# Rotary angles computed directly behind the row index, first queries rotated and transposed earlier, squares summed in another way

## What was changed

VectorE computes the angles right after the index instead of between weight and token splits, and ScalarE takes sine and cosine after the second weight tile. The first queries are multiplied, rotated and transposed before the third row product. Their eight squares with accumulation become one Square over 512 columns on ScalarE and one reduction on VectorE; the same for the third key tile. ScalarE makes the high part of the queries, the positions and the copy of the second queries before the third row copy; its Exp table is loaded earlier. The fillers after the last row product go.

```diff
@@ GpSimd
-            query_factor(0, 1)
+            sines(0)
             sines(1)
             key_sines(0)
-            sines(0)
+            query_factor(0, 1)
             key_factor(0, 2)
             key_sines(1)
             key_factor(1, 3)
+            mask_of(0)
             key_factor(2, 4)
-            mask_of(0)
@@ ScalarE
+            def query_squares(t):
+                act.wait_ge(q_out, t + 1)
+                nc.scalar.activation(sq[:], qrow[t][:], ACT.Square).then_inc(q_squares, 1)
+            def key_squares(t):
+                act.wait_ge(row_out, t + 1)
+                act.wait_ge(k_sums, G * (t - 1))
+                nc.scalar.activation(sqk[t % 2][:], kvrow[:, t, 0:NKV], ACT.Square).then_inc(k_squares, 1)
...
+            for k in range(KD // 2):
+                kv_weights_high(k)
+            trigonometry()
+            kv_weights_high(KD // 2)
             token_high(0)
             kv_weights_high(KD - 1)
             queries_out(0)
-            query_sums(0, range(H // 2))
+            query_squares(0)
             token_high(1)
-            query_sums(0, range(H // 2, H))
+            nc.scalar.activation(warm[:, 1:2], half_pi[:], ACT.Exp)
             raw_rows(0)
             token_high(2)
-            act.wait_ge(angles, 1)
-            nc.scalar.activation(trig[:, 0], dist[:], ACT.Sin, bias=half_pi[:], scale=-1.0).then_inc(trig_ready, 1)
-            nc.scalar.activation(trig[:, 1], ang[:], ACT.Sin).then_inc(trig_ready, 1)
-            nc.scalar.activation(warm[:, 1:2], half_pi[:], ACT.Exp)
             key_sums(0)
             raw_rows(1)
             token_high(3)
+            query_high(0)
             key_sums(1)
+            positions_before()
+            queries_out(1)
             raw_rows(2)
-            key_sums(2)
-            positions_before()
-            query_high(0)
-            queries_out(1)
+            key_squares(2)
@@ VectorE, behind the index: the angles in one run, then
+            for k in range(KD - 1):
+                weights_low(k)
+            token_low(0)
+            weights_low(KD - 1)
...
+            def query_sums(t):
+                dve.wait_ge(q_squares, 1)
+                nc.vector.tensor_reduce(ms[:, KT + t, :], sq[:].rearrange("p (h d) -> p h d", h=H), AX.X, ALU.add).then_inc(q_sums, 1)
...
-            token_low(2)
-            cosines(1)
-            key_cosines(0)
             cosines(0)
             query_product(qm1, "C", cos_ready, qm1_ready)
+            query_product(qm2, "S", sin_ready, qm2_ready)
+            cosines(1)
+            token_low(1)
+            rotate_queries()
+            query_sums(0)
+            token_low(2)
+            key_cosines(0)
             rotate_keys(0)
-            query_product(qm2, "S", sin_ready, qm2_ready)
             key_cosines(1)
-            rotate_queries()
             token_low(3)
             scale_keys(0)
             rotate_keys(1)
             keep_old_keys(0)
+            query_low(0)
+            turn_scales(0)
+            scale_keys(1)
+            keep_old_keys(1)
             key_cosines(2)
             key_sines(2)
-            scale_keys(1)
+            key_sums(2)
             rotate_keys(2)
-            keep_old_keys(1)
             scale_keys(2)
-            query_low(0)
-            turn_scales(0)
@@ TensorE
             transpose_tokens(3)
+            transpose_queries(0)
             project_rows(2)
-            transpose_queries(0)
+            transpose_keys(0)
             project_rows(3, range(2))
-            transpose_keys(0)
             project_rows(3, range(2, 3))
             transpose_keys(1)
             ...
             transpose_keys(2)
             project_rows(3, range(3, KD))
-            keep_busy(pt_bank[1], 2)
```

More of the change, by code:

```diff
@@ L218, in build @@
         q_ready, kv_ready, xgT_ready, xgh, xgl = [sem(n) for n in ("q_ready", "kv_ready", "xgT_ready", "xgh", "xgl")]
+        q_squares, k_squares, k_reduced = sem("q_squares"), sem("k_squares"), sem("k_reduced")
         q_out, q_sums, q_rstd, qm1_ready, qm1_pool, qm2_ready, qr_ready, qr_pool = [
@@ L368, in key_sines @@
                 pool.wait_ge(row_out, t + 1)
-                pool.wait_ge(sin_ready, 1)
+                pool.wait_ge(sin_ready, 2)
                 if t >= 2:
@@ L375, in key_factor @@
             def key_factor(t, step):
-                pool.wait_ge(k_sums, G * (t + 1))
+                pool.wait_ge(*((k_reduced, 1) if t == 2 else (k_sums, G * min(t + 1, 3))))
                 factor(t, G, step, k_rstd)
@@ L390, in query_factor @@
             def query_factor(t, step):
-                pool.wait_ge(q_sums, H * (t + 1))
+                pool.wait_ge(q_sums, H * t + 1)
                 factor(KT + t, H, step, q_rstd)
-            query_factor(0, 1)
             pool.wait_ge(trig_ready, 2)
@@ L471, in kv_weights_high @@
                 nc.scalar.activation(wkvs[0][:, k, :], wkv_raw[:, k, :], ACT.Copy).then_inc(wkvh, 1)
-            for k in range(KD - 1):
-                kv_weights_high(k)
             def queries_out(t):
@@ L482, in query_sums @@
                 act.wait_ge(q_out, t + 1)
-                if t == 1:
-                    act.wait_ge(q_sums, H)
+                act.wait_ge(q_sums, 1)
                 for h in heads:
@@ L487, in query_sums, with trigonometry @@
                     nc.scalar.activation(sq[:, at], qrow[t][:, at], ACT.Square, accum_out=ms[:, KT + t, h:h + 1]).then_inc(q_sums, 1)
+            def query_squares(t):
[5 more added lines that the diff above has]
+                nc.scalar.activation(sqk[t % 2][:], kvrow[:, t, 0:NKV], ACT.Square).then_inc(k_squares, 1)
+            def trigonometry():
+                act.wait_ge(angles, 1)
+                nc.scalar.activation(trig[:, 0], dist[:], ACT.Sin, bias=half_pi[:], scale=-1.0).then_inc(trig_ready, 1)
+                nc.scalar.activation(trig[:, 1], ang[:], ACT.Sin).then_inc(trig_ready, 1)
             def token_high(t):
@@ L755, in _ @@
             dve.wait_ge(cst_in, 16)
-            weights_low(0)
+            nc.vector.tensor_scalar(sc_qk[:, 0, :], cst[:, C_QS:C_QS + HD], 1.0, SCALE, ALU.add, ALU.mult).then_inc(qk_scales, 1)
             until(batch)
@@ L759, in _ @@
                                                  gb_f[:].unsqueeze(2).to_broadcast([P, KT, B]), ALU.is_equal))
[L760 to L765, removed]
@@ L766, in _ @@
             nc.vector.tensor_scalar(sc_qk[:, 1, :], cst[:, C_KS:C_KS + HD], 1.0, None, ALU.add).then_inc(qk_scales, 1)
             until(batch)
[L768 to L785, removed]
+            after(nc.vector.tensor_tensor(gsel[:], gsel[:], iin[:, C_KVA:C_KVA + B].unsqueeze(1).to_broadcast([P, KT, B]), ALU.mult))
@@ new lines, in _ @@
+            after(nc.vector.tensor_reduce(kvg[:], gsel[:], AX.X, ALU.add))
+            after(nc.vector.tensor_tensor(pos_f[:, TT:NA], kvg[:], gt_i[:], ALU.add))
+            after(nc.vector.tensor_tensor(ang[:], pos_f[:].unsqueeze(2).to_broadcast([P, NA, HALF]),
+                                          cst[:, C_INV:C_INV + HALF].unsqueeze(1).to_broadcast([P, NA, HALF]), ALU.mult))
+            after(nc.vector.tensor_scalar(turns[:], ang[:], 1.0 / TWO_PI, RND, ALU.mult, ALU.add))
+            after(nc.vector.tensor_scalar(turns[:], turns[:], RND, None, ALU.subtract))
@@ L786, in _ @@
+            for part in two_pi_parts():
+                after(nc.vector.scalar_tensor_tensor(out=ang[:], in0=turns[:], scalar=-part, in1=ang[:], op0=ALU.mult, op1=ALU.add))
             after(nc.vector.tensor_scalar(ang[:], ang[:], 3.1415925, -3.1415925, ALU.min, ALU.max))
             nc.vector.scalar_tensor_tensor(out=dist[:], in0=ang[:], scalar=-1.0, in1=ang[:], op0=ALU.mult, op1=ALU.max).then_inc(angles, 1)
+            for k in range(KD - 1):
+                weights_low(k)
+            token_low(0)
@@ L801, in query_product @@
                 dve.wait_ge(q_out, 1)
-                dve.wait_ge(ready, 2)
+                dve.wait_ge(ready, 1)
                 nc.vector.tensor_tensor(dst[0][:].rearrange("p (h d) -> p h d", h=H), q_bank[0][:].rearrange("p (h d) -> p h d", h=H),
@@ L808, in rotate_queries @@
                 dve.wait_ge(qm2_ready, 1)
-                dve.wait_ge(q_sums, H)
+                dve.wait_ge(q_squares, 1)
                 rotate(qrow[0][:], qm1[0][:], qm2[0][:], H, qr_ready)
@@ L819, in key_cosines @@
                     dve.wait_ge(kr_ready, 2 * (t - 1))
-                dve.wait_ge(cos_ready, 1)
+                dve.wait_ge(cos_ready, 2)
                 nc.vector.tensor_tensor(heads(km1[t % 2][:]), heads(kv_bank[t][:, 0:NKV]), rope["C"][:, TT + t:TT + t + 1, :].to_broadcast([P, G, HD]),
@@ L870, in turn_scales, with key_sums @@
                 nc.vector.tensor_scalar(turned[:, t, :], rstd[:, KT + t, :], -1.0, None, ALU.mult).then_inc(scales_turned, 1)
-            token_low(2)
-            cosines(1)
-            key_cosines(0)
+            def query_sums(t):
+                dve.wait_ge(q_squares, 1)
```

(12 more changed lines are left out.)

## The program it belongs to

```python
def cond(x):                       # paged attention, window 256, 8 query heads on 4 key heads of 64
    q, k, v = x @ Wq.T, x @ Wk.T, x @ Wv.T
    q = rope(rms(q, q_norm_scale), pos); k = rope(rms(k, k_norm_scale), pos)
    # rms: x * rsqrt(mean(x*x over 64) + 1e-6) * (1 + scale); rope: angle = pos * inv, cos and sin
    k_blocks = k_blocks.at[blk, :, off, :].set(k); v_blocks = v_blocks.at[blk, :, off, :].set(v)
    p = softmax(mask(q @ k_all.T / 16))
    return (p @ v_all) @ Wo.T
def ffn(x1):                       # 4-bit weights of 512x2048 and 2048x512, with scales and low-rank parts
    return relu(x1 @ w_up + b_up + x1 @ A @ B) @ w_down + b_down + ...
out = x + ffn(cond(x))             # x is (8, 256, 512)
```

## The kernel as it stood

| | |
|---|---|
| measured, median of 3 runs | 126.36 us (126.17 to 128.07) |
| the profiled execution: time, span of its slowest core | 127.02 us, 125.2 us |
| PE, DVE, ACT, POOL busy, share of the span | 94%, 83%, 54%, 49% |
| chain that ended last | PE 69%, DMA 8%, DVE 7%, POOL 5%, issue 4%, ACT 2% |
| TensorE clock granted | 9 tenths or more in all 40 slices |

### Profiler output for the unedited kernel

How to read it: one execution, slowest core, us unless ns; L and a number is a source line. 1 busy time by engine, 2 the same in 40 slices (tenths; PEclk the granted TensorE clock), 3 DMA queues, 4 the chain that set the end, 5 groups by cost and what they waited for, 6 DMA issues and landing times.

```text
span 125.2 us, 2243 instructions; the slowest of 8 cores (123.1 to 125.2 us)
## 1 busy us (share of the span) xinstructions
PE 117.6 (94%) x752; PEld 100.1 (80%) x752; DVE 104.2 (83%) x237; ACT 68.0 (54%) x199; POOL 61.8 (49%) x67
## 2 busy tenths in 40 slices
PE   6976899997999999999999999999999999999990
PEld 6972356885688888887988999999999999988870
DVE  1799169899989766999999779999999999999032
ACT  4010069999677889997954656444444244442000
POOL 3303780589999319992484351333333946531000
PEclk9999999999999999999999999999999999999999
DMA  3979996469989600798940000545454500000004
GB/s 72 120 112 390 378 215 171 147 130 308 299 279 356 258 5 0 254 292 275 349 181 3 0 0 5 161 165 171 169 160 169 161 22 0 0 0 5 0 0 168
DMA packets 5915, 18.63 MB, mean 149 GB/s; under 512 B 688, under 2 KB 1328, under 8 KB 5520
## 3 DMA queue, kind: packets, MB, share of 16 engines
q1 hardware_dynamic: 5136, 16.69, 43.3%
q0 software_dynamic: 480, 1.57, 4.8%
q10 hardware_dynamic: 288, 0.22, 0.7%
HBM read 17.96 MB, written 0.52 MB: 148 GB/s over the span
## 4 chain that ended last, share of the span: by engine, by line
PE 69%; DMA 8%; DVE 7%; POOL 5%; issue 4%; ACT 2%; SPq 1%; DVEq 0%; POOLq 0%
PE bank L1002 47%; DMA wq_raw<-wq 8%; PE bank L1147 4%; PE bank L1029 4%; PE bank L1129 3%; PE bank L1019 3%; PE bank L1117 3%; POOL rstd L365 2%; DVE sm L906 2%; PE bank L1213 2%; POOL km L372 1%; POOL rope_S L399 1%; DVE xgTL L746 1%; PE bank L1070 1%; DVE pt L913 1%
## 5 line engine op out<-in xcount | busy, mean ns | idle before, releaser
L441 POOL TENSOR_TENSOR low<-full,high 128x512 fp32r<-128x512 f32 x16 | 21.0, 1314 | 30.0 <-ACT high L583 30.0
L583 ACT ACTIVATE high<-full 128x512 fp32r<-128x512 f32 x32 | 19.7, 632 | 22.4 <-DVE full L935 22.4
L940 DVE TENSOR_TENSOR low<-full,high 128x512 fp32r<-128x512 f32 x16 | 23.9, 1494 | 0.0
L1002 PE MATMUL bank<-x1H,high 128*128 128x256 f32 x64 | 18.4, 287 | 0.0
L1002 PE MATMUL bank<-x1H,low 128*128 128x256 f32 x64 | 18.0, 281 | 0.0
L1002 PE MATMUL bank<-x1L,high 128*128 128x256 f32 x64 | 17.9, 280 | 0.0
L935 DVE SCALAR_TENSOR_TENSOR full<-int,s_up 128x512 f32<-128x512 int32 x16 | 16.5, 1028 | 0.0
L1002 PEld LDWEIGHTS bank<-x1H,high 128*128 128x128 f32 x64 | 12.1, 188 | 1.0 <-POOL low L441 0.5
L1002 PE MATMUL bank<-high,x2H 128*128 128x512 f32 x32 | 12.6, 395 | 0.0
L1002 PE MATMUL bank<-high,x2L 128*128 128x512 f32 x32 | 12.6, 394 | 0.0
L935 DVE SCALAR_TENSOR_TENSOR full<-int,s_dn 128x512 f32<-128x512 int32 x16 | 12.6, 787 | 0.0
(11 more groups left out here) (175 smaller groups left out, 281.3 us busy)
## 6 DMA issues: line engine op xcount, KB each, us to landing
int<-w_steps SPq DMA_DIRECT2D x16, 512.0 KB, 8.8
wkv_raw<-wkv SPq DMA_DIRECT2D x2, 512.0 KB, 10.4
upB_raw<-up_b SPq DMA_DIRECT2D x1, 1024.0 KB, 8.6
s_up<-s_up_in SPq DMA_DIRECT2D x1, 1024.0 KB, 12.0
wo_raw<-wo SPq DMA_DIRECT2D x1, 1024.0 KB, 6.4
xT_raw<-xT SPq DMA_DIRECT2D x2, 256.0 KB, 7.4
wq_raw<-wq SPq DMA_DIRECT2D x2, 256.0 KB, 9.5
wq_raw<-wq SPq DMA_DIRECT2D x1, 512.0 KB, 11.1
```

Of the source, the lines that this page charges most:

```text
L441: nc.gpsimd.tensor_tensor(low_w, full_w, high_w.bitcast(F32), ALU.subtract).then_inc(low_up, 1)
L583: nc.scalar.activation(half_of(slots[j % SLOTS][HIGH], half), half_of(slots[j % SLOTS][FULL], half), ACT.Copy).then_inc(high, 1)
L940: nc.vector.tensor_tensor(low_w, full_w, high_w.bitcast(F32), ALU.subtract).then_inc(low_dn, 1)
L1002: mm = nc.tensor.matmul(dst, w, m, start=(first and i == 0), stop=(last and i == len(pairs) - 1))
```

## A guess before measuring

The chain to the first scores, not one engine's load, was taken as the bound. Later queries' gain was offset by delays up to the third key tile, summing to +0.3 us: 126.7 us, range 125.3 to 127.9.

## Measured

New time over old: 1.051, so slower.

The changed kernel takes 133.9 us, median of 5 runs (132.18 to 144.78), against 126.36 before. The ratio is 1.051, with a 95% interval of 1.045 to 1.057; by the ratio that is 6.4 us slower. The forecast of 126.7 us (125.3 to 127.9) missed.

A forecast was written before the change was run, and what follows sets the result against it.

The forecast's parts named there:

- when the angles end, and no wait for the queries: VectorE's angles, straight after the index, done by about 17 us; TensorE's 0.64 us wait for rotated queries goes.
- the third row product done at about 30.0 us: Third row product's result, copied from 29.28 us before, comes at about 30.0, with query transposes now ahead of it.
- added 0.7 us to the slowest core: Third row product's result on the profiled core: copied from 29.28 us before, forecast at about 30.0.
- scaling takes 0.41: VectorE's scaling of the third key tile after GpSimd's factor: 0.41 us, so its transposes start near 34.4 us.
- added 1.35: GpSimd's factor for the third key tile: forecast to end at 34.0 us, where it ended at 32.65 before.
- An idle TensorE of some 2 us: TensorE's idle time ahead of the third key transposes, put at some 2 us.
- added 0.3: Start of the first scores: near 35.5 us against 35.22 before; +0.3 us, passed on by the attention to the end.
- its way to clearly slower: TensorE, idle before the third key transposes, loses its clock, running 4 us at half speed: about 130.5 us; chance 0.10.
- priced them at nothing: Early angles fit inside VectorE's 3.51 us idle time until 16.49 us, waiting for key weights; no cost added.

## Review

### Why the prediction was wrong

The main cause of the loss is that TensorE stood idle for 3.67 us ahead of the third key tile's transposes and ran behind that at half its clock. Two things made the wait together: GpSimd's mask and query products, which held VectorE's scaling of the keys, and the longer way of the third tile's squares, from ScalarE over a reduction on VectorE to GpSimd. With GpSimd held back and those squares put back on ScalarE, all else of the change kept, the wait was 0.98 us, the clock stayed up, and the ratio to the kernel before fell from 1.051 to 1.011 (1.002 to 1.020).

- **Right: when the angles end, and no wait for the queries.** The forecast had the angles done at about 17 us and no wait for the rotated queries. Measured: 16.70, and no wait. It also had the third row product done at about 30.0 us, and its copy began at 29.79; there luck helped. The forecast added 0.7 us to the slowest core, which ran late before. On one and the same core, core 4, that copy moved from 28.46 to 29.79, by 1.33 us, with the row index 0.29 us earlier.
- **The step that failed most: "scaling takes 0.41".** The scaling of the third key tile was priced alone, as in the profile before. It took 1.41, because GpSimd's query product starts 0.03 us before its factor's end is booked and VectorE, woken by that same factor, starts 0.13 us later and then waits out the product. The second tile's scaling came 0.9 us late in the same way: an operation of 8 columns ahead of it took 1.02 us beside the mask, and 0.15 with GpSimd held back. That moved the reduction and the third factor, which ended 3.1 us later than before on core 4 (31.59, then 34.67), where the forecast added 1.35. An idle TensorE of some 2 us thus became 3.67, and the first scores came 3.4 us later (34.17, then 37.58), where the forecast added 0.3. With GpSimd made to wait until the third tile was scaled, the scaling took 0.43 and the wait was 1.90, about what the forecast had. In the kernel before, VectorE was already at work on tiles in SBUF when the mask came, and there the mask was the one to give way: 1.83 us, against 1.01 in the changed kernel. The Trainium skill, GPSIMD Engine Reference, Specifications, has the SBUF interfaces shared with VectorE, with contention where a VectorE instruction has two SBUF inputs or a 2-port mode. The trace agrees: the scaling, with two SBUF inputs, went from 0.41 to 1.41 us.
- **The clock: named, and set aside.** The forecast had the fall of the clock as its way to clearly slower, at 0.10, by 3.8 us. The clock fell on all eight cores, and with the wait cut to 1.90 us, the length that the forecast itself had, still on six. Keeping TensorE busy through the wait with 13 fillers kept it at 1.00 and brought the ratio from 1.051 to 1.040, about 1.4 us; so the fall was far likelier than thought and cost less, since the half-rate stretch is in good part fillers, and of the 1.6 us that the second scores then gained, 0.45 went again on the way to the third, where TensorE waited for the fourth key tile. The Trainium skill, TensorE: Matmul & The Clock Gate, Part 1, says that the lower clock is the resting state and work releases it. The trace agrees: on core 4 the clock was 0.50 in the stretch behind the wait, and 1.00 again by 42 us.
- **The early angles were not free.** The forecast priced them at nothing: it put them into idle time of VectorE, read on the slowest core, where the key weights came late (their first high part at 15.76 us, on the other seven cores at 12.5 to 14.6). Where they come earlier, the angles hold back the sines, the third weight tile and so the first token tile's low part. With the angles alone moved in the kernel before, the ratio was 1.013 (1.009 to 1.018): 0.76 us on a core whose clock held, more on those where TensorE's wait for that tile took the clock down. The changed kernel shows both: behind waits of 2.79 and 2.55 us ahead of that tile's product the clock fell to 0.50 on cores 0 and 2, whose spans of 132.4 and 130.5 us are the longest of the eight. So a part of the slowest core's loss is the angles' too.
- **The squares.** With only the third tile's squares put back, the time stayed at 134.01 us (127.34 before on that chip). Freed 1.5 us sooner, GpSimd's products just held VectorE sooner; the wait was still 3.36. With GpSimd held back, putting the squares back took the wait from 1.90 to 0.98 us.

What stays open: the query transposes ahead of the third row product were not tried alone. With GpSimd held back and the squares put back, core 0 began the first token tile's low part 0.75 us later than core 0 of the kernel before (18.84 against 18.09) and the first scores 0.88 us later, with the row index within 0.02 us. That leaves the transposes, and all else of the change, about 0.1 us of the delay on that core. The two chips differ, so this is a reading and no test.

### What to carry to other kernels

When one engine computes a small factor that another waits for, look at what the first engine does next: if it starts a long operation at once, price the waiting operation with that one running, not alone, or let the long one wait for the consumer. A wait of TensorE is to be costed with the half-rate stretch behind it, and closing one of two causes of a wait may show little until the other is closed too. An idle stretch that is to take moved work should be read on several cores; the slowest one may owe it to its own late transfer.

### What the runs showed of the hardware

- Which of the two engines was held went by who was at work on SBUF tiles when the other came. The same mask took 1.83 us where VectorE was in a row of operations on SBUF tiles, and 1.01 where it came during a split that reads a PSUM bank; in the second case VectorE's next operation, of 8 columns, took 1.02 us and not 0.15.
- VectorE operations that read a PSUM bank were not held: with GpSimd's products put behind the third scaling, four key splits (one input in a bank, one in SBUF) took 0.88 us together, 0.22 each, beside a query product of 1.28 us.
- The length of a wait alone did not tell whether the clock would fall: behind 2.09 us ahead of the first row product, on core 4 of the changed kernel, it stayed at 1.00. With GpSimd held back, behind 1.90 us ahead of the third key tile, it fell to 0.50 on core 0 and stayed at 1.00 on core 2.
